# Part of the source rows of the first edge stage: picked by TensorE with one-hot products, not gathered by GpSimd

## The chip, the cores and the metric

One core of one Trainium2 chip. The metric is the device time of one execution in microseconds; the time before is a median of three runs.

## The reference, cut to what matters

3125 nodes of 64 features and 53125 edges (sorted by destination). The first layer is an attention over edges, the second an edge network. The change touches only the attention's way of fetching K and V of each edge's source node.

```python
xn = _layernorm(x, ln1_g, ln1_b)
Q = (xn @ w_q).reshape(N, H, HD); K = (xn @ w_k).reshape(N, H, HD); V = (xn @ w_v).reshape(N, H, HD)
alpha = (Q[row] * K[col]).sum(-1) / np.sqrt(HD)
a_exp = jnp.exp(alpha)
denom = jax.ops.segment_sum(a_exp, row, num_segments=N)
m = V[col] * (a_exp / (denom[row] + 1e-16))[:, :, None]
out = jax.ops.segment_sum(m, row, num_segments=N).reshape(N, DIM)
```

## The kernel before

The 53125 edges are 416 tiles of 128, four tiles to a group (G = 4), so 104 groups; they run in 13 rounds of 8 groups (RING = 8). Both edge stages go through these groups in order. Each engine has its own program, and semaphores set the order between them.

A node preamble normalizes x (in `cen`), turns it, and projects it to Q, K and V. K and V of all nodes are stored to `kv_table` in HBM, Q to `q_table`. Then comes the first edge stage. For each group b:

- GpSimd (POOL) issues four indirect DMAs (`gather`, L485), one for each tile, which fetch 128 rows of K and V into `kv[b]`. It runs up to eight groups ahead, since `kv` has eight buffers, and waits for `vals_made` of the group that used the buffer before.
- SyncE (SP) fetches the indices, the destination rows and a window of 128 rows of Q for each tile (`qwin`).
- ScalarE (ACT) makes `spread`, the one-hot of destinations by window row (L818, L824), one group ahead, and takes the exponentials twice (L840, L844).
- TensorE (PE) repeats Q by edge, one group ahead (`expand`, L600), and sums the weighted values into windows (L622) once `vals` is there.
- VectorE (DVE) makes `collect` (L1091), the product with K (L1116), its sum over a head (L1123), the weighted V (L1131), and adds the four windows of the group before into `acc` (L1106).

The second edge stage has the other split: three tiles of a group are gathered by GpSimd, and the rows of the fourth are picked by TensorE from SBUF. For this DVE makes `hot`, 25 one-hot blocks of 125 nodes by 512 edges (four groups' fourth tiles) in bf16 (`make_hot`, L1220), and PE multiplies 25 of them with the node features, split into three bf16 pieces (`embed`, L709). `repeat_sources` (L689) and `make_distance` (L898) prepare what `make_hot` compares with.

Names that the change and the prediction touch: `rounds` calls each engine's body for round 0, for a hardware loop over the rounds between, and for the last one. In `edges0` of PE the order for a group is: expand of the next group, wait for `vals_made`, sums. In `exps` of ACT it is: spread of the next group, wait for `alpha_made`, exponentials. In `edges0` of DVE it is: collect, wait for the gathered rows, product, reduction, wait for the exponential, values, window adds of the group before.

Of the kernel before, what the change touches and what calls it, by code (L numbers as in the profile page):

```python
# [20 lines left out]
BF16 = mybir.dt.bfloat16  # L21
I32 = mybir.dt.int32
ALU = mybir.AluOpType
# [7 lines left out]
P = 128  # L31
# [13 lines left out]
VD = D + H  # L45
EPS = 1e-5
# [80 lines left out]

def norm_events(n, piece):

    return sum(len(pieces) for pieces in NORMS[:n]) + piece + 1  # L130


def build(nc, x, srcg, dstT, dstrow, eaT, wqkv, wo, ff1w, ff1b, ff2w, weT, w1T, w2T, cols, rows,
          q_table, kv_table, h_table, rel_table, out):
    with ExitStack() as ctx:
# [47 lines left out]
        x1_sb = sb("x1_sb", [NP, NT, D])  # L183
# [27 lines left out]
        ident_b = sb("ident_b", [GROUPS, GROUPS], BF16)  # L211
# [15 lines left out]
        weights = ps_node[1][:, 0:G * H]  # L227

        src_rows = [ps_spare[0], ps_node[1]]

# [62 lines left out]
        hot_used = sem("hot_used")  # L293
# [8 lines left out]
        added1 = sem("added1")  # L302

# [36 lines left out]
        def _(sp):  # L340
# [49 lines left out]
            def next_inputs(r, first, last):  # L390
                if last:
                    return
                for b in range(RING):
                    group = r * RING + b

                    sp.wait_ge(kv_landed[b], 16 * G * (r + 1))
# [13 lines left out]
            for b in range(RING):  # L410
                sp.wait_ge(kv_landed[b], 16 * G * ROUNDS)
                sp.dma_start(idx[b][:, :], srcg[b]).then_inc(idx_landed[b], 16)
# [30 lines left out]
        def _(pool):  # L443
# [45 lines left out]
            def gather_kv(r, first, last):  # L489
                for b in range(RING):  # L490
                    pool.wait_ge(idx_landed[b], 16 * (r + 1))
                    if not first:

                        pool.wait_ge(vals_made, (r - 1) * RING + b + 1)
                    pool.sem_inc(gathers_begun, 1)
                    gather(b, G, kv_table[:, :], 2 * D, kv_landed)
# [36 lines left out]
        def _(pe):  # L533
# [69 lines left out]

            def edges0(r, first, last_round):
                if first:
                    expand(0, 0, True)
                for b in range(RING):
                    group = r * RING + b
                    if b + 1 < RING:
                        expand(r, b + 1, first)  # L610
                    elif not last_round:
                        expand(r + 1, 0, False)
                    if last_round and b == RING - 1:
                        keep_warm(WARM_UPS["last sums"])
# [68 lines left out]
            def repeat_sources(batch, slot, first):  # L683

                if not first:
                    pe.wait_ge(distance_made, batch - 1)
                for j in range(BATCH):
                    for k in range(2):
                        last = nc.tensor.matmul(src_rows[slot][0:NP, j * P:(j + 1) * P],  # L689
                                                ident_b[:, bass.ds(batch * BATCH + j, 1)].to_broadcast([GROUPS, NP]),  # L690
                                                src_parts[:, k, :], start=(k == 0), stop=(k == 1))
                last.then_inc(src_rows_made, 1)

            def embed(r, b, first):
# [19 lines left out]
                if b % BATCH == BATCH - 1:  # L714
                    nc.tensor.sem_inc(hot_used, 1)
# [43 lines left out]
        def _(act):  # L759
# [66 lines left out]

            def exps(r, first, last):
# [141 lines left out]
        def _(dve):  # L969
# [102 lines left out]
            nc.vector.tensor_copy(ident_b[:, :], ident[0:GROUPS, 0:GROUPS])  # L1072
# [12 lines left out]

            def make_collect(r, b, first, used, made):
# [9 lines left out]
            def add_windows(group, b, rows, was_summed, was_added, none_before):  # L1096
# [4 lines left out]
                dve.wait_ge(was_summed, group + 1)  # L1101
                for j in range(G):
                    if not (none_before and j == 0):
                        dve.wait_ge(was_added, group * G + j)
                    window = acc[0:rows, bass.ds(bases[j], P)]
                    nc.vector.tensor_tensor(window, window, ps_sum[b % 2][0:rows, j * P:(j + 1) * P],  # L1106
                                            ALU.add).then_inc(was_added, 1)

            def edges0(r, first, last_round):
                for b in range(RING):  # L1110
                    group = r * RING + b
                    make_collect(r, b, first, summed, collect_made)

                    dve.wait_ge(kv_landed[b], 16 * G * (r + 1))
# [3 lines left out]
                                            kv[b][:, :, 0:D], ALU.mult).then_inc(prod_made, 1)  # L1118
                    dve.wait_ge(prod_made, group + 1)
                    if not (first and b < 2):  # L1120
# [4 lines left out]
                                            AX.X, ALU.add).then_inc(alpha_made, 1)  # L1125

# [14 lines left out]
            add_windows(GROUPS - 1, (RING - 1) % 2, VD, summed, added, False)  # L1141
# [122 lines left out]
            dve.wait_ge(emptied_act, last_of("h1T", 1)[1])  # L1264
            dve.wait_ge(emptied_dve, last_of("h1T", 1)[2])
            link(nc.vector.tensor_copy(positions, iota_w[:, :]))

# [15 lines left out]
            def edges1(r, first, last_round):  # L1283
                for b in range(RING):
# [23 lines left out]
                    if begins and left_of:  # L1308
                        dve.wait_ge(distance_made, batch + 1)
                        dve.wait_ge(hot_used, batch - 1)  # L1310
# [76 lines left out]
```

## Time and profile before

| what | value |
|---|---|
| median of 3 runs | 1053.04 us (1051.55 to 1054.84) |
| the profiled execution's own time | 1057.14 us |
| its span | 1055.3 us |
| busy in the span | PE 825.0, DVE 741.2, ACT 454.9, POOL 721.3 us |
| granted TensorE clock, mean | 0.753 |
| first gather of the first edge stage | 46.68 us |
| last window add of that stage ends | 575.01 us |
| gathers of the second edge stage | 632.7 to 1025.6 us |

The span goes from the first to the last instruction; 1.84 us of the execution's own time lie around it. The busy shares of a whole span mix the preamble, the two edge stages and the node stages, which have different limits. TensorE's clock has two levels, 2.4 GHz (1.0) and 1.2 GHz (0.5).

### The profile page before, as it was taken

The page shows a single profiled execution, that of the slowest core. Times are in us where ns is not written, and L with a number is a line of the kernel's source. Part 1 is how long each engine was busy: PE and PEld are TensorE (multiplying, and loading weights), DVE is VectorE, ACT ScalarE, POOL GpSimd, SP SyncE. Part 2 cuts the span into 40 slices and gives each one's busy share as a digit, 9 for nine tenths or more (in the row PEclk, how much of TensorE's full clock was granted, in tenths as well). Part 3 has the DMA queues.
Part 4 walks back from the last instruction along what each step waited for, and adds up shares of the span by engine and source line. Part 5 has one row for each costly group of instructions (what it writes and reads, how often), then busy time and mean ns, then how long its engine had stood idle before and what let it go on. Part 6 is the DMA issues. An engine that isn't in the chain of part 4 may idle for free.

```text
span 1055.3 us, 24965 instructions
## 1 busy us (share of the span) xinstructions
PE 825.0 (78%) x5947; PEld 719.9 (68%) x5947; DVE 741.2 (70%) x2243; ACT 454.9 (43%) x1148; POOL 721.3 (68%) x757
## 2 busy tenths in 40 slices
PE   4566776767667667767677975999999999999988
PEld 3466766666567566766666655888877877787764
DVE  8256656665656566566654867999999999899872
ACT  3323323323333233233222335666666666666561
POOL 8177777777777777777773207777777777777760
PEclk9985555555655655555555797999999999999998
DMA  4545444444444445444521011222222222222211
GB/s 98 152 115 126 110 106 103 106 107 106 103 104 109 104 104 106 107 102 105 107 66 29 1 31 32 48 47 45 44 44 44 44 44 44 45 45 44 44 26 31
DMA packets 151772, 78.68 MB, mean 75 GB/s; under 512 B 110690, under 2 KB 138802, under 8 KB 151738
## 3 DMA queue, kind: packets, MB, share of 16 engines
q1 hardware_dynamic: 127961, 40.37, 17.3%
q0 software_dynamic: 23776, 37.91, 16.0%
q8 instruction: 14, 0.23, 0.1%
q14 instruction: 21, 0.16, 0.1%
HBM read 74.02 MB, written 4.14 MB: 74 GB/s over the span
## 4 chain that ended last, share of the span: by engine, by line
POOL 56%; issue 21%; PE 10%; DVE 8%; DMA 2%; ACT 1%; POOLq 1%; DVEq 1%; SPq 0%; ACTq 0%
POOL kv L485 56%; DVE acc L1279 2%; PE ps_edge L709 2%; DVE ff_space L1220 1%; DVE columns L1220 1%; DMA kv<-kv_table,idx 1%; PE ps_spare L576 1%; PE ps_node L576 1%; PE ps_edge L576 1%; DVE cen L995 1%; DVE stat L994 1%; PE ps_sum L637 1%; DVEq L1270 1%; DVE columns L1154 1%; PE ps_sum L668 1%
## 5 line engine op out<-in xcount | busy, mean ns | idle before, releaser
L485 POOL DMA_INDIRECT kv<-kv_table,idx x416 | 393.6, 946 | 148.2 <-issue 126.3
L485 POOL DMA_INDIRECT kv<-h_table,idx x312 | 299.0, 958 | 125.9 <-issue 94.2
L622 PE MATMUL ps_sum<-collect,vals 128*68 128x128 f32 x832 | 198.6, 418 | 156.8 <-DVE vals L1131 156.8
L622 PEld LDWEIGHTS ps_sum<-collect,vals 128*68 128x68 f32 x832 | 159.0, 224 | 176.9 <-issue 147.7
L600 PEld LDWEIGHTS ps_edge<-qwin,spread 128*128 128x128 f32 x832 | 185.0, 325 | 13.7 <-issue 13.5
L600 PE MATMUL ps_edge<-qwin,spread 128*128 128x64 f32 x832 | 183.7, 400 | 12.6 <-DMA qwin<-q_table 12.5
L840 ACT ACTIVATE ps_node<-alpha 128x16 f32<-128x16 f32 x104 | 19.5, 187 | 360.6 <-DVE alpha L1123 360.6
L1106 DVE TENSOR_TENSOR acc<-acc,ps_sum 68x128 f32 x416 | 118.2, 284 | 65.2 <-issue 22.1
L928 ACT ACTIVATE apart<-iota_w,minus_rel 128x128 bf16<-128x128 f32 x416 | 131.3, 386 | 0.0
L709 PE MATMUL ps_edge<-kv_sb,ff_space 125*128 125x192 bf16 x1300 | 117.5, 248 | 17.6 <-ACT kv_sb L909 10.7
L1279 DVE TENSOR_TENSOR acc<-acc,ps_sum 64x128 f32 x416 | 118.8, 286 | 15.7 <-PE ps_sum L735 1.3
L1116 DVE TENSOR_TENSOR prod<-ps_edge,kv 128x256 f32<-128x256 f32 x104 | 44.2, 425 | 120.7 <-DMA kv<-kv_table,idx 104.5
L709 PEld LDWEIGHTS ps_edge<-kv_sb,ff_space 125*128 125x128 bf16 x1300 | 109.3, 99 | 28.7 <-issue 11.4
L709 PE MATMUL ps_edge<-kv_sb,columns 125*128 125x192 bf16 x1300 | 115.9, 246 | 7.8 <-DVE columns L1220 7.8
L709 PEld LDWEIGHTS ps_edge<-kv_sb,columns 125*128 125x128 bf16 x1300 | 108.0, 98 | 18.1 <-DVE columns L1220 12.4
L952 ACT ACTIVATE vals<-prod 128x256 f32<-128x256 f32 x104 | 43.3, 417 | 134.9 <-DVE prod L1313 134.9
L1220 DVE TENSOR_SCALAR columns<-away 125x512 bf16<-125x512 bf16 x325 | 95.5, 299 | 3.1
L1220 DVE TENSOR_SCALAR ff_space<-away 125x512 bf16<-125x512 bf16 x325 | 93.5, 297 | 3.7 <-ACT away L898 0.8
L735 PE MATMUL ps_sum<-collect,vals 128*64 128x128 f32 x832 | 68.4, 285 | 9.5 <-ACT vals L952 9.5
L818 ACT ACTIVATE away<-drow,minus_p 128x512 bf16<-128x512 bf16 x104 | 73.5, 707 | 0.1
L1091 DVE TENSOR_TENSOR collect<-ps_node,rel 128x512 f32<-128x512 f32 x104 | 70.9, 681 | 3.4 <-issue 2.9
L702 PE MATMUL ps_edge<-weT_sb,ea 128*128 128x256 f32 x208 | 73.1, 433 | 0.0
(215 smaller groups left out, 785.2 us busy)
## 6 DMA issues: line engine op xcount, KB each, us to landing
drow<-rel_table SPq DMA_DIRECT2D x104, 128.0 KB, 3.1
qwin<-q_table SPq DMA_DIRECT2D x416, 32.0 KB
ea<-in_eaT SPq DMA_DIRECT2D x416, 16.0 KB
kv<-kv_table,idx POOLq DMA_INDIRECT x416
kv<-h_table,idx POOLq DMA_INDIRECT x312
idx<-in_srcg SPq DMA_DIRECT2D x208, 2.0 KB
out<-h_sb SPq DMA_DIRECT2D x6, 125.0 KB
kv_table<-kv_sb SPq DMA_DIRECT2D x1, 728.0 KB
```

The source lines that it names most:

```text
L485: pool.indirect_dma_start(out=kv[b][:, j, 0:width], out_offset=None, in_=table, in_offset=bass.IndirectOffsetOnAxis(ap=idx[b][:, j:j + 1], ...
L600: last = nc.tensor.matmul(ps_edge[b % 2][:, j * D:(j + 1) * D], spread[b % 2][:, j, :], qwin[b][:, j, :], start=True, stop=True)
L622: last = nc.tensor.matmul(ps_sum[b % 2][0:VD, j * P:(j + 1) * P], vals[b % 2][:, j, :], collect[b % 2][:, j, :], start=True, stop=True)
L702: nc.tensor.matmul(bank[:, PIECES3 * D:(PIECES3 + G) * D], ea[b][:, :], weT_sb[:, :], start=True, stop=True)
L709: last = nc.tensor.matmul(bank[:, 0:PIECES3 * D], hot[b // BATCH][:, t, (b % BATCH) * P:(b % BATCH + 1) * P], h_pieces[:, t, :, :].rearran ...
L735: last = nc.tensor.matmul(ps_sum[b % 2][j % 2 * D:(j % 2 + 1) * D, j * P:(j + 1) * P], vals[b % 2][:, j, 0:D], collect[b % 2][:, j, :], st ...
L818: nc.scalar.activation(away[b % 2][:, :], drow[b][:, :], ACT.Abs, bias=minus_p[:, :]).then_inc(away_made, 1)
L928: ins = nc.scalar.activation(apart[b % 2][:, j, :], iota_w[:, :], ACT.Abs, bias=minus_rel[:, bass.ds(group * G + j, 1)])
L1091: nc.vector.tensor_tensor(collect[b % 2][:, :, :], positions.unsqueeze(1).to_broadcast([P, G, P]), rel[:, bass.ds(group * G, G)].unsqueeze ...
L1106: nc.vector.tensor_tensor(window, window, ps_sum[b % 2][0:rows, j * P:(j + 1) * P], ALU.add).then_inc(was_added, 1)
L1220: ins = nc.vector.tensor_scalar(hot[slot][:, t, :], away_from[slot][0:NP, :], float(t), None, ALU.is_equal)
L1279: nc.vector.tensor_tensor(window, window, ps_sum[b % 2][half, j * P:(j + 1) * P], ALU.add).then_inc(added1, 1)
```

## The change

In three of every four groups of the first edge stage (b % 4 is 1, 2 or 3; `OWN0`) tile 3 is no longer gathered. TensorE picks the normed x of its source nodes out of SBUF by 25 one-hot products in bf16 (`pick`; x is in three bf16 pieces that lie where `kv_sb` was, once that is stored), ACT copies the result (`keep_picked`), TensorE turns it with three products with the identity, which also add the pieces (`turn`), ACT applies the norm's scale and bias (`keep_turned`), TensorE projects it to K and V (`project`), and ACT writes it into `kv[b]` (`keep_projected`). The steps of a group are spread over PE's and ACT's steps of four groups. DVE makes the one-hots, 25 of 125 x 384 in bf16 for a batch of four groups, a few after each of its instructions, two batches ahead. PE repeats the sources (`repeat_own`) and ACT makes the distances (`make_distance_own`) once in a batch. Ahead of the stage ACT and DVE split x into three pieces, DVE makes the one-hots of the first two batches, and PE and ACT fill the pipeline for groups 1 to 3. The cut diff:

```diff
+OWN0 = (1, 2, 3)
+OWN_PARTS = [range(0, 6), range(6, 12), range(12, 18), range(18, NT)]
...
+            def repeat_own(batch, first):
+                if not first:
+                    pe.wait_ge(distance_own_made, batch)
+                for i, a in enumerate(OWN0):
+                    for k in range(2):
+                        last = nc.tensor.matmul(src_rows_own[:, i * P:(i + 1) * P], ...
...
+            def pick(r, b, first, last):
+                if not is_own(b) or last and b >= RING:
+                    return
+                if own_rank(b) == 0:
+                    pe.wait_ge(hot_own_made, 2 * r + b // BATCH + 1)
+                if first and own_below(r, b) == 0:
+                    pe.wait_ge(xpiece_made, PIECES3 * len(HALVES))
+                if not (first and own_below(r, b) == 0):
+                    pe.wait_ge(picked_kept, own_below(r, b))
+                for t in range(NT):
+                    ins = nc.tensor.matmul(picked_ps, hot[...][:, t, at:at + P], h_pieces[:, t, :, :]...
...
             def edges0(r, first, last_round):                                  # PE
                 if first:
                     expand(0, 0, True)
+                    pe.wait_ge(src_parts_made, 1)
+                    for n in range(3):
+                        repeat_own(n, n == 0)
+                    for b in range(-3, 0):
+                        pick(0, b + 4, True, False)
+                        if b >= -1:
+                            project(0, b + 2, True, False)
+                        if b >= -2:
+                            turn(0, b + 3, True, False)
                 for b in range(RING):
...
+                    if b % BATCH == 1 and not last_round:
+                        repeat_own(2 * r + b // BATCH + 3, False)
+                    pick(r, b + 4, first, last_round)
+                    project(r, b + 2, first, last_round)
+                    turn(r, b + 3, first, last_round)
...
             def exps(r, first, last):                                          # ACT
                 if first:
                     make_spread(0, 0, True)
+                    act.wait_ge(kv_stored, 16 * node_dmas(PIECES))
+                    for half in range(2):
+                        split_x(0, half)
+                    for n in range(2):
+                        make_distance_own(n, n, True)
+                    for k in range(1, PIECES3):
+                        for half in range(2):
+                            split_x(k, half)
+                    make_distance_own(2, 0, False)
+                    keep_picked(0, 1, True, False)
+                    keep_turned(0, 1, True, False)
+                    keep_picked(0, 2, True, False)
                 for b in range(RING):
...
+                    if b % BATCH == 2 and not last:
+                        make_distance_own(2 * r + b // BATCH + 3, (b // BATCH + 1) % 2, False)
+                    keep_turned(r, b + 2, first, last)
+                    keep_projected(r, b + 1, first and b + 1 < RING, last)
+                    keep_picked(r, b + 3, first, last)
                     act.wait_ge(alpha_made, group + 1)
...
             def edges0(r, first, last_round):                                  # DVE
+                    parts = [] if last_round else list(OWN_PARTS[b % BATCH])
+                    if b % BATCH == 0 and parts:
+                        dve.wait_ge(distance_own_made, 2 * r + half + 3)
+                        dve.wait_ge(picked, (2 * r + half + 1) * len(OWN0))
                     make_collect(r, b, first, summed, collect_made)
+                    one_hots(1)
-                    dve.wait_ge(kv_landed[b], 16 * G * (r + 1))
+                    dve.wait_ge(kv_landed[b], 16 * pooled(b) * (r + 1))
+                    if is_own(b):
+                        dve.wait_ge(own_kept, own_below(r, b) + 1)
... product ...
+                    one_hots(1)
... reduction ...
+                    one_hots(2)
... values ...
-                        add_windows(group - 1, (b - 1) % 2, VD, summed, added, first and b == 1)
+                        add_windows0(group - 1, (b - 1) % 2, first and b == 1, one_hots)   # one_hots(1) after each add
+                    one_hots(NT)
+            dve.wait_ge(bank_filled, last_of("xnT", 1)[0] + 1)
+            for half in range(2):
+                leave_x(0, half)
+            dve.wait_ge(distance_own_made, 1)
+            make_hot_own(0, range(NT))
+            for half in range(2):
+                leave_x(1, half)
+            dve.wait_ge(distance_own_made, 2)
+            make_hot_own(1, range(NT))
```

The exponential weights move into the bank of `positions`. `ident_b` grows to 128 x 128. The copy of `positions` ahead of the second edge stage goes, and the semaphore `hot_used` gives way to `emb_made` there.

## Rows read from the trace of the kernel before

**Rows 1.** Busy time of each engine in the two edge stages, then clock and DMA share

```profile
core 0: us, PE busy (x) PEld busy (x) DVE busy (x) ACT busy (x) POOL busy (x), PEclk, DMA share, GB/s
95.00:540.00 445.00, 310.66 (x1424) 294.03 (x1424) 268.47 (x713) 140.37 (x357) 336.41 (x357) 0.53 0.46 105
...
660.00:1030.00 370.00, 345.82 (x3695) 292.35 (x3693) 334.25 (x1205) 235.35 (x624) 277.75 (x292) 1.00 0.22 43
```

**Rows 2.** Chain that ended last, by engine: the page

```profile
POOL 56%; issue 21%; PE 10%; DVE 8%; DMA 2%; ACT 1%; POOLq 1%; DVEq 1%; SPq 0%; ACTq 0%
```

**Rows 3.** Groups of instructions: count, busy us, mean ns, idle before them

```profile
L485 POOL DMA_INDIRECT kv<-kv_table,idx x416 | 393.6, 946 | 148.2 <-issue 126.3
L485 POOL DMA_INDIRECT kv<-h_table,idx x312 | 299.0, 958 | 125.9 <-issue 94.2
...
L1220 DVE TENSOR_SCALAR ff_space<-away 125x512 bf16<-125x512 bf16 x325 | 93.5, 297 | 3.7 <-ACT away L898 0.8
```

**Rows 4.** Waits, in total, times, longest

```profile
DVE prod L1116 <- DMA kv<-kv_table,idx: 104.5, 99, 2.5
```

**Rows 5.** Instructions in order of time: VectorE, one group of the first stage

```profile
348.64 0.42 DVE L1116 TENSOR_TENSOR prod<-ps_edge,kv 128x256 f32<-128x256 f32 x1 [0.88 <-DMA kv<-kv_table,idx]
349.10 0.42 DVE L1123 TENSOR_REDUCE alpha<-prod 128x16 f32<-128x256 f32 x1
349.77 0.42 DVE L1131 TENSOR_TENSOR vals<-kv,ps_node 128x256 f32<-128x256 f32 x1 [0.25 <-ACT ps_node L840]
350.42 1.53 DVE L1106 TENSOR_TENSOR acc<-acc,ps_sum 68x128 f32 x4 [0.22 <-issue]
351.87 0.68 DVE L1091 TENSOR_TENSOR collect<-ps_node,rel 128x512 f32<-128x512 f32 x1
```

**Rows 6.** The same view: VectorE, one group of the second stage

```profile
708.12 0.42 DVE L1305 TENSOR_REDUCE prod<-ps_edge 128x64 f32<-128x256 f32 x1
...
709.28 0.27 DVE L1279 TENSOR_TENSOR acc<-acc,ps_sum 64x128 f32 x1
...
711.52 0.42 DVE L1305 TENSOR_REDUCE prod<-ps_edge 128x64 f32<-128x256 f32 x1
```

**Rows 7.** The same view: TensorE, its work at either level of its clock

```profile
65.24 1.93 PE L622 MATMUL ps_sum<-collect,vals 128*68 128x128 f32 x8 [2.34 <-DVE vals L1131]
...
69.73 1.09 PE L622 MATMUL ps_sum<-collect,vals 128*68 128x128 f32 x8 [0.96 <-DVE vals L1131]
70.74 1.10 PE L600 MATMUL ps_edge<-qwin,spread 128*128 128x64 f32 x8
...
645.68 3.81 PE L709 MATMUL ps_edge<-kv_sb,ff_space 125*128 125x192 bf16 x25 [10.72 <-ACT kv_sb L909]
...
649.79 2.23 PE L709 MATMUL ps_edge<-kv_sb,ff_space 125*128 125x192 bf16 x25
```

**Rows 8.** The same view: both stages' beginnings

```profile
46.68 1.04 POOL L485 DMA_INDIRECT kv<-kv_table,idx  x1 [21.61 <-DMA kv_table<-kv_sb]
...
53.13 3.67 PE L600 MATMUL ps_edge<-qwin,spread 128*128 128x64 f32 x16 [12.49 <-DMA qwin<-q_table]
...
56.31 0.42 DVE L1131 TENSOR_TENSOR vals<-kv,ps_node 128x256 f32<-128x256 f32 x1 [0.25 <-ACT ps_node L840]
...
632.03 1.11 PE L689 MATMUL ps_spare<-src_parts,ident_b 104*125 104x128 bf16 x8 [2.04 <-ACT acc L915]
...
633.17 0.69 ACT L898 ACTIVATE away<-ps_spare,minus_first 125x512 bf16<-125x512 f32 x1 [1.20 <-PE ps_spare L689]
...
633.90 2.24 DVE L1220 TENSOR_SCALAR ff_space<-away 125x512 bf16<-125x512 bf16 x10 [0.77 <-ACT away L898]
...
634.61 1.71 ACT L909 ACTIVATE kv_sb<-x_sb 125x832 bf16<-125x832 f32 x3
```

**Rows 9.** The same view: the end of the first edge stage

```profile
565.91 0.94 POOL L485 DMA_INDIRECT kv<-kv_table,idx  x1 [0.30 <-issue]
...
570.90 0.42 DVE L1131 TENSOR_TENSOR vals<-kv,ps_node 128x256 f32<-128x256 f32 x1 [0.25 <-ACT ps_node L840]
...
573.48 1.53 DVE L1106 TENSOR_TENSOR acc<-acc,ps_sum 68x128 f32 x4 [0.48 <-PE ps_sum L622]
```

More of the change, by code:

```diff
@@ L125, in node_dmas, with is_own, own_rank, own_below @@
     return sum(len(node_cuts(ts)) - 1 for ts in pieces)
+def is_own(b):
+    return b % BATCH in OWN0
+def own_rank(b):
+    return sum(a < b % BATCH for a in OWN0)
+def own_below(r, b):
+    return (2 * r + b // BATCH) * len(OWN0) + own_rank(b)
 def norm_events(n, piece):
@@ new lines, in turn @@
+            def turn(r, b, first, last):
+                if not is_own(b) or last and b >= RING:
+                    return
+                below = own_below(r, b)
+                pe.wait_ge(picked_kept, below + 1)
+                if not (first and own_below(r, b - 1) == 0):
+                    pe.wait_ge(own_kept, own_below(r, b - 1))
+                if not (first and below == 0):
+                    pe.wait_ge(turned_kept, below)
+                for k in range(PIECES3):
+                    ins = nc.tensor.matmul(turned_ps, picked_sb[:, k * D:(k + 1) * D], ident_b[:, :],
+                                           start=(k == 0), stop=(k == PIECES3 - 1))
+                ins.then_inc(turned, 1)
@@ L604, in edges0, with project @@
+            def project(r, b, first, last):
+                if not is_own(b) or last and b >= RING:
+                    return
+                below = own_below(r, b)
+                pe.wait_ge(turned_kept, below + 1)
+                if not (first and below == 0):
+                    pe.wait_ge(own_kept, below)
+                nc.tensor.matmul(projected_ps, turned_sb, wqkv_sb[:, D:3 * D], start=True, stop=True
+                                 ).then_inc(projected, 1)
             def edges0(r, first, last_round):
@@ L825, in make_spread, with make_distance_own, split_x, keep_picked @@
                                      bias=1.0, scale=-1.0).then_inc(spread_made, 1)
+            def make_distance_own(batch, slot, first):
+                act.wait_ge(src_rows_own_made, batch + 1)
+                if not first:
+                    act.wait_ge(hot_own_made, batch - 1)
+                nc.scalar.activation(away_own[slot], src_rows_own, ACT.Identity,
+                                     bias=minus_first[0:NP, :]).then_inc(distance_own_made, 1)
+            def split_x(k, half):
+                if k:
+                    act.wait_ge(xleft_made, (k - 1) * len(HALVES) + half + 1)
+                ts = HALVES[half]
+                nc.scalar.activation(h_pieces[:, ts.start:ts.stop, k, :], sbuf_nodes(cen, ts), ACT.Copy
+                                     ).then_inc(xpiece_made, 1)
+            def keep_picked(r, b, first, last):
+                if not is_own(b) or last and b >= RING:
+                    return
+                below = own_below(r, b)
+                act.wait_ge(picked, below + 1)
+                if not (first and below == 0):
+                    act.wait_ge(turned, below)
+                nc.scalar.activation(picked_sb, picked_ps, ACT.Copy).then_inc(picked_kept, 1)
+            def keep_turned(r, b, first, last):
+                if not is_own(b) or last and b >= RING:
+                    return
+                below = own_below(r, b)
+                act.wait_ge(turned, below + 1)
+                if not (first and below == 0):
+                    act.wait_ge(projected, below)
+                nc.scalar.activation(turned_sb, turned_ps, ACT.Identity, bias=cols_sb[:, 1:2], scale=cols_sb[:, 0:1]
+                                     ).then_inc(turned_kept, 1)
+            def keep_projected(r, b, first, last):
+                if not is_own(b) or last and b >= RING:
+                    return
+                act.wait_ge(projected, own_below(r, b) + 1)
+                if not first:
+                    act.wait_ge(vals_made, r * RING + b - RING + 1)
+                nc.scalar.activation(kv[b % RING][:, POOLED, :], projected_ps, ACT.Copy).then_inc(own_kept, 1)
             def exps(r, first, last):
@@ L1083, in _, with leave_x, make_hot_own @@
             link(nc.vector.tensor_copy(positions, iota_w[:, :]))
+            def leave_x(k, half):
+                ts = HALVES[half]
+                dve.wait_ge(xpiece_made, k * len(HALVES) + half + 1)
+                nc.vector.tensor_tensor(sbuf_nodes(cen, ts), sbuf_nodes(cen, ts),
+                                        h_pieces[:, ts.start:ts.stop, k, :], ALU.subtract).then_inc(xleft_made, 1)
+            def make_hot_own(slot, parts):
+                for t in parts:
+                    ins = nc.vector.tensor_scalar(hot[slot][:, t, 0:len(OWN0) * P], away_own[slot], float(t), None,
+                                                  ALU.is_equal)
+                    if t == NT - 1:
+                        ins.then_inc(hot_own_made, 1)
             def make_collect(r, b, first, used, made):
```

78 lines of the change are left out of this document (55 added, 23 removed).

## The prediction

> **What bounds the kernel now.** I read the windows by stage first. In the first edge stage no engine is full: PE 310.7, DVE 268.5 and POOL 336.4 of 445 us; in the second DVE and PE are busy for over 90% [rows 1]. So the stages have different limits. The chain puts 56% of the span on POOL and 21% on "issue" [rows 2], and the group table shows why: a gather is 946 ns long and the idle time before nearly all of them is "issue" [rows 3]. The first stage's gathers run from 46.68 [rows 8] to 565.91 [rows 9]: 519.2 us / 415 = 1.251 us each, 5.00 us for a group of four. DVE waits for landed rows 99 times, 104.5 us in all [rows 4]. GpSimd's issue of gathers bounds this stage, and DVE is the next in line.
>
> **GpSimd.** 78 of 416 gathers go (three in a batch of four groups, 26 batches). A batch then takes 13 x 1.251 = 16.3 us, 4.07 us a group. If nothing else bound, the stage would lose up to 78 x 1.251 = 97.6 us.
>
> **VectorE without the new work.** From a group's product to its collect is 351.87 - 348.64 = 3.23 us, the collect 0.68 and a gap of 0.03 follow [rows 5]: a group needs 3.94 us even when its rows are there. That is 1.06 below 5.00 and already near GpSimd's new 4.07.
>
> **VectorE's one-hots.** A batch gets 25 of them, 6.25 a group, 384 wide. The row of before is 512 wide, 297 ns long [rows 3], but ten in a row take 2.24 us [rows 8]: (2.24 - 0.28) / 9 = 0.22 us apart, so records overlap. For 384 I take 0.19 us, between 0.16 (in proportion to width) and 0.22 (no gain). What one adds to the chain depends on where it goes. After the collect: 0.19. After the product: an instruction of this form frees the engine about 0.08 before its record ends, so 0.34 + 0.19 in place of the 0.46 to the reduction: 0.07. After the reduction two of them fill the 0.67 in which the exponential is awaited (349.10 to 349.77): 0.34 + 2 x 0.19, so 0.05. Between window adds: four adds take 1.53 [rows 5], (1.53 - 0.28) / 3 = 0.42 apart, since each waits for the one before; with a one-hot between, the second stage takes (711.52 - 709.28) / 4 = 0.56 a pair [rows 6]. That is 0.14 more, 0.11 at the narrower width; 2.25 x 0.11 = 0.25. In all 0.56 us a group: 3.94 + 0.56 = 4.50 us. Bounds: 4.35 if the one-hots hide nearly wholly, and 3.94 + 6.25 x 0.19 = 5.13 if nothing hides. The saturated second stage (3.40 us for one reduction, one product, four adds and six one-hots [rows 6], whose durations sum to 3.7) says that overlap is real, so I stay near the lower one. DVE, not GpSimd, is then the bound.
>
> Their bf16 form might also hold up GpSimd: the gathers run at 946 ns in the first stage, without one-hots, and at 958 ns in the second, with 6.25 a group [rows 3], 12 ns more. The Trainium skill ("SBUF — State Buffer", section "Who interferes with whom") states that a VectorE instruction in a two-port mode, which tensor_scalar can enter, shuts GpSimd out of a shared port pair for its whole length, and that descriptor generation starves meanwhile. By that rule each one-hot would hold up the gathers (rival 4 has the time); by the trace the sum changes by nothing.
>
> **ScalarE.** By the nearest rows (a copy 512 wide at 0.69, a split of all 1600 columns of x at 1.71 [rows 8]) three copies of 128 to 192 wide are some 0.3 each, 0.9 us in three groups of four, and a distance of 0.6 in each batch. ACT is busy 140 of 445 us [rows 1], 1.6 a group; it goes to 2.4 of 4.5. Behind these copies stand the exponentials, and DVE waits for those: PE's pick would have to come over 2 us late before they delay DVE. I cost ACT at nothing while PE keeps up.
>
> **TensorE.** Its time depends on its clock. Four sums take 1.93 us at 1.2 GHz and 1.09 at 2.4; an expand 3.67 / 2 = 1.83 [rows 8] and 1.10; 25 picks 3.81 (mostly at the low level) and 2.23 [rows 7]. Turn is three bf16 products (1.11 / 8 = 0.14 each at the low level, half at the high), project two records like those of a sum (0.24 or 0.14 each). An own group is thus 8.5 low and 4.9 high, a group without pick 3.8 or 2.2, the repeated sources of a batch 0.8 or 0.4. A batch: 30.0 low (7.5 a group), 17.3 high (4.33 a group). The stage now runs at 0.53, though PE is 70% busy [rows 1], because PE idles for vals in each group; the second stage, 93% busy, has 1.0. In the new stage PE is saturated at the low level, which is what preceded each rise (65.24 to 68.8 busy, then sums at 1.09 [rows 7]); at the high level it idles only in the group without pick, some 2 us. So it holds the high level most of the time and falls at times: with 0.15 of the time low PE needs 1 / (0.85 / 4.33 + 0.15 / 7.5) = 4.62. PE and DVE bind nearly equally; I take 4.60 us a group, with 4.37 to 5.05 as the forecast's own band.
>
> **The start.** Here the change adds time that nothing covers. Values of group 0 begin at 56.31, set by the Q windows' landing, after which expand runs at 53.13 [rows 8]. The new fill queues behind that expand on PE: expand(0) to 54.96; six repeats 0.84 to 55.8; distance, ACT, to 56.5; 25 one-hots x 0.19 to 61.2; x's second piece subtracted on DVE, two of about 1.0, to 63.2; third piece on ACT to 64.1. Now the pick of group 1 (3.8) to 68.0, copy 68.5, pick 2 (2.2), turn, copies to 71.8, pick 3 to 74.0. DVE waits for that third pick ahead of its first collect: 0.68, a one-hot, product and reduction give alpha at 76; ACT by then has its keeps and a table load behind it, so values of group 0 begin near 77.0. That is 20.7 us late. If the picks run faster or overlap better it is 15, if slower 25. GpSimd runs on meanwhile: its eight buffers last 26 + 6 gathers, near to 79, so it is no later than DVE.
>
> **The sum.** The stage ends at 77.0 + 96 groups x 4.60 (rounds 0 to 11) + 7 x 3.94 for the last round, which makes no one-hots, + 4.1 from the last values to the last add (573.48 + 1.53 - 570.90 [rows 9]) = 550.3 us. Before: 575.0. So -24.7 us. The lost waits for the last landing are in it. The second stage is the same; the copy of `positions` dropped ahead of it (0.3 us on DVE) lies under ACT's split, for which the first pick there waits 10.72 us [rows 7], and would be worth 0.3 if it did not. SP keeps its order: its index loads wait for three landings, not four, and nobody waits for SP. The profiled execution took 1057.14 (span 1055.3), so 1032.4; it is 4.1 above the median of the runs, so the median should be 1028. Break-even is at (575.0 - 108.7) / 96 = 4.86 us a group.
>
> **Rivals.**
> 1. *TensorE's clock falls in every batch and takes the bound* (the slower side). If PE drops in each group without pick and is at the low level for 0.4 of the time, it needs 1 / (0.6 / 4.33 + 0.4 / 7.5) = 5.21 us a group: end at 608.9, +33.9, 1087. It decides from 0.26 of the time at the low level on. For it: the stage now sits at 0.53, and a gap of 2.3 us stood ahead of the slow sums at 65.24 [rows 7]. Against it: a late PE does not idle. At the low level throughout it would be 7.5 us a group and about 1307, which needs a saturated PE that never rises; [rows 7] speak against it. Chances 0.15 and 0.02.
> 2. *The one-hots do not hide on DVE*: 5.13 us a group, end 601.2, +26.2, 1079. For it: more waits between DVE's instructions than in the second stage. Against it: [rows 6]. Chance 0.11.
> 3. *GpSimd stays the bound*, everything else hides: 4.07 a group, end 499.4, -75.6, 977. It needs DVE at its bare 3.94 and PE always high. Chance 0.04.
> 4. *One-hots shut GpSimd out*: each for its 0.26 us, 6.25 x 0.26 = 1.63 on top of 4.07, 5.70 a group, +81, 1134. [rows 3] speak against it. Chance 0.02.
> The main forecast has 0.66.
>
> **How the numbers follow.** The forecast's own band, 4.37 to 5.05 us a group, is 1006 to 1072; the range of 8 in 10 reaches up over rival 2 and part of rival 1 and leaves out rivals 3 and 4: 1004 to 1080. A change within 0.3% (3 us, what a measurement of this kernel can tell from none) needs 4.83 to 4.89 a group: 0.07. Faster: 0.04 from rival 3 and 0.57 of the main forecast, 0.61. Slower: 0.30 from rivals 1, 2 and 4 and 0.02 from the top of the main forecast, 0.32.
>
> **What would show it.** The gathers' gap before them named by DVE's values, not "issue", and GpSimd some 90% as busy as it could be. DVE over 90% busy in the stage with groups 4.6 us apart. First values near 77. PE's granted clock from 0.53 to 0.8 or more. The last round at about 3.9 us a group. It is wrong if product waits for `own_kept` (TensorE and ScalarE late), if values wait for the exponential for more than 0.3 us in many groups, or if the start costs over 25 us.

## Result: 989.4 us, 6% faster, and two and a half times the forecast gain

The changed kernel's median is 989.41 us (984.91 to 991.01, 4 runs) against 1053.55 in the same runs: a ratio of 0.9386 (95% interval 0.935 to 0.9422). The forecast was 1028 with 1004 to 1080 as its range, so the direction was right, and the gain of 64 us was not the 25 that were forecast. Run again on another chip beside the kernel before, it came to 990.08, ratio 0.9418 (0.9391 to 0.9445).

The profiled execution's span fell from 1055.3 to 986.3 us, by 69.0. First the windows of the profile after, with the same columns as [rows 1]; this stage lies between 80 and 490 us, the second edge stage between 600 and 980.

```profile
80.00:490.00 410.00, 398.76 (x3945) 368.11 (x3943) 372.06 (x1374) 223.74 (x636) 301.58 (x314) 1.00 0.49 111
...
600.00:980.00 380.00, 356.71 (x3669) 294.42 (x3667) 331.36 (x1190) 232.85 (x615) 270.89 (x286) 0.99 0.21 42
```

In the stage TensorE went from 70% to 97% busy and from a granted clock of 0.53 to 1.00, VectorE from 60% to 91%. GpSimd is no busier than before (74% and 76%). The second stage is as it was. The chain that ended last was POOL's for 56% before [rows 2] and is now shared:

```profile
DVE 35%; issue 21%; POOL 21%; PE 14%; DVEq 5%; ACT 2%; DMA 1%; SPq 1%; POOLq 1%; ACTq 0%
```

VectorE in one group of the changed kernel, from collect to collect (start, duration), which answers to [rows 5]:

```profile
253.55 0.68 DVE L1279 TENSOR_TENSOR collect<-ps_node,rel 128x512 f32<-128x512 f32 x1
254.15 0.25 DVE L1269 TENSOR_SCALAR ff_space<-x_space 125x384 bf16<-125x384 bf16 x1
254.32 0.41 DVE L1320 TENSOR_TENSOR prod<-ps_edge,kv 128x256 f32<-128x256 f32 x1
254.65 0.25 DVE L1269 TENSOR_SCALAR ff_space<-x_space 125x384 bf16<-125x384 bf16 x1
254.82 0.41 DVE L1328 TENSOR_REDUCE alpha<-prod 128x16 f32<-128x256 f32 x1
255.15 0.41 DVE L1269 TENSOR_SCALAR ff_space<-x_space 125x384 bf16<-125x384 bf16 x2
255.48 0.42 DVE L1337 TENSOR_TENSOR vals<-kv,ps_node 128x256 f32<-128x256 f32 x1
256.12 0.28 DVE L1294 TENSOR_TENSOR acc<-acc,ps_sum 68x128 f32 x1 [0.22 <-issue]
256.32 0.25 DVE L1269 TENSOR_SCALAR ff_space<-x_space 125x384 bf16<-125x384 bf16 x1
256.53 0.28 DVE L1294 TENSOR_TENSOR acc<-acc,ps_sum 68x128 f32 x1
256.74 0.25 DVE L1269 TENSOR_SCALAR ff_space<-x_space 125x384 bf16<-125x384 bf16 x1
256.95 0.28 DVE L1294 TENSOR_TENSOR acc<-acc,ps_sum 68x128 f32 x1
257.15 0.25 DVE L1269 TENSOR_SCALAR ff_space<-x_space 125x384 bf16<-125x384 bf16 x1
257.37 0.28 DVE L1294 TENSOR_TENSOR acc<-acc,ps_sum 68x128 f32 x1
257.75 0.69 DVE L1279 TENSOR_TENSOR collect<-ps_node,rel 128x512 f32<-128x512 f32 x1
```

In this group no wait for rows is left, and none for the exponential. Seven one-hots stand in the group, yet it takes 257.75 - 253.55 = 4.20 us. Between window adds they cost nothing: the adds start 0.41 to 0.42 apart (256.12, 256.53, 256.95, 257.37), as they did with nothing between them [rows 5].

The stage's two ends: the first values, the values of group 96 (the first of the last round), the last values, the last adds.

```profile
75.62 0.42 DVE L1337 TENSOR_TENSOR vals<-kv,ps_node 128x256 f32<-128x256 f32 x1 [0.92 <-ACT ps_node L1013]
...
476.85 0.42 DVE L1337 TENSOR_TENSOR vals<-kv,ps_node 128x256 f32<-128x256 f32 x1 [0.25 <-ACT ps_node L1013]
...
503.12 0.42 DVE L1337 TENSOR_TENSOR vals<-kv,ps_node 128x256 f32<-128x256 f32 x1 [0.25 <-ACT ps_node L1013]
...
505.52 1.53 DVE L1294 TENSOR_TENSOR acc<-acc,ps_sum 68x128 f32 x4 [0.30 <-DVE acc L1294]
```

The last add ends at 507.05, where it ended at 575.01 [rows 9]: 68.0 of the 69.0 us. A group takes (476.85 - 75.62) / 96 = 4.18 us in rounds 0 to 11 and (503.12 - 476.85) / 7 = 3.75 in the last.

### The profile page after: what moved, and what is told of

It reads as the page before. It is cut to its first block, busy times and chain, and to the rows that moved or that the text cites. A ratio compares the mean times of both kernels' runs of the same rounds, so it can differ in the third digit from the quotient of the medians.

```text
span 986.3 us, 31634 instructions
## 1 busy us (share of the span) xinstructions
PE 886.5 (90%) x8449; PEld 768.3 (78%) x8449; DVE 831.2 (84%) x2896; ACT 535.2 (54%) x1415; POOL 657.6 (67%) x679
## 4 chain that ended last, share of the span: by engine, by line
DVE 35%; issue 21%; POOL 21%; PE 14%; DVEq 5%; ACT 2%; DMA 1%; SPq 1%; POOLq 1%; ACTq 0%
POOL kv L527 21%; DVE acc L1294 6%; DVE ff_space L1269 5%; DVE columns L1269 5%; DVE alpha L1328 4%; DVE prod L1320 3%; DVE acc L1491 2%; PE ps_spare L670 2%; DVE ff_space L1436 2%; DVEq L1286 2%; DVE vals L1337 1%; PE ps_edge L821 1%; DVE columns L1436 1%; PE ps_edge L642 1%; DVE collect L1279 1%
## 5 line engine op out<-in xcount | busy, mean ns | idle before, releaser
L527 POOL DMA_INDIRECT kv<-kv_table,idx x338 | 329.8, 976 | 122.9 <-issue 97.6
L734 PE MATMUL ps_sum<-collect,vals 128*68 128x128 f32 x832 | 113.3, 279 | 16.3 <-DVE vals L1337 16.3
L642 PE MATMUL ps_edge<-qwin,spread 128*128 128x64 f32 x832 | 106.8, 272 | 13.4 <-DMA qwin<-q_table 13.2
L642 PEld LDWEIGHTS ps_edge<-qwin,spread 128*128 128x128 f32 x832 | 102.3, 194 | 14.5 <-issue 13.4
L734 PEld LDWEIGHTS ps_sum<-collect,vals 128*68 128x68 f32 x832 | 88.7, 139 | 28.9 <-issue 14.5
L670 PE MATMUL ps_spare<-kv_sb,ff_space 125*128 125x192 bf16 x975 | 89.4, 250 | 6.8 <-ACT kv_sb L950 5.6
L670 PEld LDWEIGHTS ps_spare<-kv_sb,ff_space 125*128 125x128 bf16 x975 | 83.3, 101 | 7.8 <-issue 5.7
L1269 DVE TENSOR_SCALAR ff_space<-x_space 125x384 bf16<-125x384 bf16 x325 | 81.8, 270 | 7.3 <-ACT x_space L942 7.3
L670 PE MATMUL ps_spare<-kv_sb,columns 125*128 125x192 bf16 x975 | 87.8, 247 | 0.0
```

The costliest lines, as they stand in the source:

```text
L527: pool.indirect_dma_start(out=kv[b][:, j, 0:width], out_offset=None, in_=table, in_offset=bass.IndirectOffsetOnAxis(ap=idx[b][:, j:j + 1], ...
L642: last = nc.tensor.matmul(ps_edge[b % 2][:, j * D:(j + 1) * D], spread[b % 2][:, j, :], qwin[b][:, j, :], start=True, stop=True)
L670: ins = nc.tensor.matmul(picked_ps, hot[b // BATCH % 2][:, t, at:at + P], h_pieces[:, t, :, :].rearrange("p k d -> p (k d)"), start=(t == ...
L1269: ins = nc.vector.tensor_scalar(hot[slot][:, t, 0:len(OWN0) * P], away_own[slot], float(t), None, ALU.is_equal)
```

## Experiments

Periods are taken from each profile as (last values - first values) / 103, the values of the first stage being one instruction a group: 4.996 us before, 4.150 in the changed kernel, 4.175 in its second profile (experiment 6). For rounds 0 to 11 alone the two profiles give 4.18 and (477.33 - 73.58) / 96 = 4.21, so 0.03 is what two profiles of one kernel differ by. Times of a single run scatter by 3 to 4 us, and GpSimd's first gather alone moved between 42.0 and 47.3 us from profile to profile, so the periods decide.

**1. One-hots left out, with TensorE's work kept.**

```diff
-                    parts = [] if last_round else list(OWN_PARTS[b % BATCH])
-                    if b % BATCH == 0 and parts:
+                    parts = [] if last_round or b % BATCH != BATCH - 1 else [NT - 1]
+                    if b % BATCH == 0 and not last_round:
```

One of a batch's 25 one-hots stays.

> Leaves out 24 of the 25 one-hots that VectorE makes for each batch inside the stage (the two batches made ahead of the stage stay and are used again), so the picked rows are not those of the sources. The changed kernel needs 4.18 us a group. Theory A (VectorE's own chain of instructions binds, TensorE and GpSimd are close behind): without the one-hots VectorE needs 3.75 to 3.8, and the next limit shows, GpSimd's 13 gathers (13 x 1.251 / 4 = 4.07) or TensorE's work (about 4.1): 4.07 to 4.12 us a group, 6 to 11 us off the whole. Theory B (TensorE, busy for 97% of the stage, binds): 4.18 stays, nothing changes in the time. By the prediction's price of 0.56 us a group for the one-hots, VectorE alone would fall to 3.94 and the same next limits would show. The gathers' mean duration, 976 ns in the changed kernel, returns to 946 ns if the one-hots are what lengthens it.

Measured: 973.99 us, period 4.019. The windows of 90 to 470 us say what binds:

```profile
90.00:470.00 380.00, 380.00 (x3776) 352.03 (x3775) 281.11 (x778) 220.33 (x615) 285.12 (x303) 1.00 0.52 116
```

TensorE is busy for 380.00 of 380 us. Its own floor is thus 4.02 to 4.03 us a group, and it was not what held the changed kernel at 4.15 to 4.18. Theory B falls. The period is below the 4.07 that I expected, for GpSimd does not bind here: its first gather is 31 us ahead of VectorE's first values (44.3 and 75.3), and VectorE never waits for rows in this window.

**2. Five products in a pick, not 25, one-hots kept.**

```diff
-                for t in range(NT):
+                for t in range(5):
                     ins = nc.tensor.matmul(picked_ps, ...
...
-                                           start=(t == 0), stop=(t == NT - 1))
+                                           start=(t == 0), stop=(t == 4))
```

> TensorE multiplies 5 one-hot blocks in place of 25 in each pick (the other 20 are left out, so the picked rows are wrong for most edges); 1.3 us of TensorE work a group goes at the high clock. Theory A (VectorE binds): the period stays at 4.18 us a group, as long as the clock holds. Theory B (TensorE binds): it falls to GpSimd's 4.07 to 4.11. On the clock: TensorE then idles over 1 us a group as in the kernel before, so the granted clock falls from 1.00 to 0.55 to 0.8, and expand and sums (3.8 us at the low level) may take the bound: up to 4.4.

Measured: 984.2 us, period 4.126; in rounds 0 to 11 (471.78 - 73.1) / 96 = 4.153 against 4.18 and 4.21. The 20 products that are gone cost at most 0.03 to 0.05 us a group, hardly more than two profiles of one kernel differ by.

```profile
90.00:470.00 380.00, 318.68 (x2275) 281.19 (x2275) 347.47 (x1298) 205.67 (x592) 288.48 (x301) 0.83 0.51 115
```

TensorE is down to 84% busy, its clock to a mean of 0.83 (some stretches at 1.2 GHz, the others at 2.4), and VectorE is as busy as before (347 of 380). The period stays. With experiment 1 this shows that VectorE's chain of instructions binds (theory A).

**3. Both left out.** The edits of 1 and 2 together.

> Both at once: 24 of 25 one-hots and 20 of 25 products of each pick are left out. Theory A: GpSimd's gathers are what is left, 13 x 1.251 / 4 = 4.07 us a group, with the idle time ahead of a gather named by issue and the product waiting for landed rows; 10 us below the changed kernel. If TensorE's clock falls and binds, 4.2 to 4.5. The gathers' mean is 946 ns.

Measured: 961.95 us, period 3.931, in rounds 0 to 11 (450.07 - 71.6) / 96 = 3.942, not the 4.07 of GpSimd that I expected. First the gathers, then VectorE's values (duration min/median/max, first and last start):

```profile
L527 POOL DMA_INDIRECT kv<-kv_table,idx x338: 940/944/1579, 46.1 to 468.5; - x169
...
L1337 DVE TENSOR_TENSOR vals<-kv,ps_node x104: 420/421/422, 71.6 to 476.5; 128x256 f32<-128x256 f32 x104
```

The gathers run at (468.5 - 46.1) / 337 = 1.253 us, but they began 25 us ahead of the values, and in 104 groups that lead shrinks to 8 us (468.5 and 476.5). A producer with a lead need not be as fast as its consumer over a finite stage. From 3 to 2 the 24 one-hots of a batch cost 4.153 - 3.942 = 0.21 us a group.

The 3.942 looks like the bare 3.94 of the prediction, but is put together otherwise. A collect after a round's turn, and a group without any one-hot:

```profile
258.63 0.69 DVE L1279 TENSOR_TENSOR collect<-ps_node,rel 128x512 f32<-128x512 f32 x1 [0.56 <-issue]
...
262.47 0.68 DVE L1279 TENSOR_TENSOR collect<-ps_node,rel 128x512 f32<-128x512 f32 x1
263.07 0.41 DVE L1320 TENSOR_TENSOR prod<-ps_edge,kv 128x256 f32<-128x256 f32 x1
263.51 0.42 DVE L1328 TENSOR_REDUCE alpha<-prod 128x16 f32<-128x256 f32 x1
264.19 0.42 DVE L1337 TENSOR_TENSOR vals<-kv,ps_node 128x256 f32<-128x256 f32 x1 [0.25 <-issue]
264.83 1.54 DVE L1294 TENSOR_TENSOR acc<-acc,ps_sum 68x128 f32 x4 [0.22 <-issue]
266.28 0.68 DVE L1279 TENSOR_TENSOR collect<-ps_node,rel 128x512 f32<-128x512 f32 x1
```

From collect to collect this is 3.81 us. The product starts 0.60 after the collect, not 0.71, since nothing is awaited between them. The mean comes to 3.94 by what is not in each group: a late collect where a round (0.56) or a batch (0.18 in the mean) begins, some 0.09 us a group, and the one-hot that is left, 0.05.

**4. One-hots of 512 columns.**

```diff
-                    ins = nc.vector.tensor_scalar(hot[slot][:, t, 0:len(OWN0) * P], away_own[slot], float(t), None,
+                    ins = nc.vector.tensor_scalar(hot[slot][:, t, :], away_wide[slot], float(t), None,
```

> Every one-hot is 512 wide in place of 384 (the last 128 columns are not used), all else the same. Theory A: each costs VectorE 0.217 in place of 0.17 us back to back, 6.25 x 0.047 = 0.29 us a group, 4.47, so +28 us in the stage and +2 in the start, if none of it hides; if the ones between window adds behave as in the second stage (0.56 a pair in place of 0.42) the 2.25 pairs alone cost 0.32 and the rest 0.19, 4.69, +49 us. Theory B: 4.18 stays, +2 us of the start.

Measured: 1000.32 us, period (511.9 - 75.7) / 103 = 4.235. The 128 columns more are set to -1 ahead and used by nobody. Only 0.06 to 0.09 us a group more, where 0.29 to 0.5 were expected. Two of its window adds with a one-hot between:

```profile
252.94 0.28 DVE L1298 TENSOR_TENSOR acc<-acc,ps_sum 68x128 f32 x1 [0.16 <-issue]
253.15 0.28 DVE L1273 TENSOR_SCALAR ff_space<-x_space 125x512 bf16<-125x512 bf16 x1
253.36 0.28 DVE L1298 TENSOR_TENSOR acc<-acc,ps_sum 68x128 f32 x1
```

The pair takes 253.36 - 252.94 = 0.42, as at 384 columns. So width is not why a pair took 0.56 in the second stage.

**5. Another order of the start.** TensorE repeats the sources ahead of `expand(0)`; the first one-hots come ahead of the subtractions.

```diff
                 if first:
-                    expand(0, 0, True)
                     pe.wait_ge(src_parts_made, 1)
                     for n in range(3):
                         repeat_own(n, n == 0)
+                    expand(0, 0, True)
...
+                    for n in range(2):
+                        make_distance_own(n, n, True)
                     make_spread(0, 0, True)
                     act.wait_ge(kv_stored, 16 * node_dmas(PIECES))
                     for half in range(2):
                         split_x(0, half)
-                    for n in range(2):
-                        make_distance_own(n, n, True)
...
+            dve.wait_ge(distance_own_made, 1)
+            make_hot_own(0, range(NT))
             for half in range(2):
                 leave_x(0, half)
-            dve.wait_ge(distance_own_made, 1)
-            make_hot_own(0, range(NT))
```

> The start in another order, nothing left out: TensorE repeats the sources ahead of expand(0), so they no longer wait for the Q windows; ScalarE makes the first two distances ahead of its wait for the stored K and V; VectorE makes the first batch's one-hots ahead of the first subtraction. In the changed kernel the first pick begins at 61.88 us and group 0's values at 75.62. If the start is the serial chain that the prediction wrote down (repeats, distance, 25 one-hots, subtraction, third piece, pick), the first pick begins at 53 to 55 and the values of group 0 near 67 to 69, and the whole is 6 to 9 us below the changed kernel. Rival: GpSimd's gathers, which run since 44.44, bind over the stage as a whole (338 x 1.27 = 429 us), so an earlier start only makes VectorE wait for landed rows: less than 3 us gained.

Measured: a median of 980.24 us (976.52 to 981.43, 5 runs), ratio 0.9312 (0.9288 to 0.9337) to the kernel before, against 990.08 for the changed kernel on the same chip, a little more than the 6 to 9 us expected. Its first pick begins at 55.26 (61.88 in the changed kernel), though Q's windows landed 3 us later in this profile, and the values at 68.27:

```profile
43.33 4.31 DVE L1269 TENSOR_SCALAR ff_space<-x_space 125x384 bf16<-125x384 bf16 x25 [0.58 <-ACT x_space L942]
...
53.53 1.94 PE L642 MATMUL ps_edge<-qwin,spread 128*128 128x64 f32 x8 [7.81 <-DMA qwin<-q_table]
...
55.26 3.96 PE L670 MATMUL ps_spare<-kv_sb,ff_space 125*128 125x192 bf16 x25
...
68.27 0.42 DVE L1337 TENSOR_TENSOR vals<-kv,ps_node 128x256 f32<-128x256 f32 x1 [0.94 <-ACT ps_node L1013]
```

This version beats both kernels. Its first values come 7.4 us earlier than the changed kernel's 75.62, and 5.3 earlier than the 73.58 of the profile of experiment 6; its period of 4.142 is within what two profiles of one kernel differ by. So 5 to 7 of the 9.8 us are seen in the start, and the rival (GpSimd binds, the start is worth nothing) falls. What each of the three moves gives was not tried.

**6. The changed kernel again**, as control.

> The changed kernel as it is, beside the one with the other start on the same chip: 984 to 991 us.

Measured: a median of 990.08 us (985.76 to 993.51, 6 runs), within the 984 to 991 expected.

**7. One-hots in a row.** All of a group's follow its window adds.

```diff
                     make_collect(r, b, first, summed, collect_made)
-                    one_hots(1)
... product, -one_hots(1), reduction, -one_hots(2), values ...
-                        add_windows0(group - 1, (b - 1) % 2, first and b == 1, one_hots)
+                        add_windows0(group - 1, (b - 1) % 2, first and b == 1, lambda count: None)
                     one_hots(NT)
```

> All one-hots of a group are made in a row behind its window adds, none between VectorE's other instructions; nothing is left out. Theory A (they cost little because they run in gaps in which VectorE waits for its own results anyway): without gaps each costs its 0.17 us of the back-to-back row, 6.25 x 0.17 = 1.06 us on a base of 3.94, near 5.0 us a group, +75 to +85 us, about as slow as the kernel before plus its later start. Theory B (VectorE has slack behind TensorE): 4.2 to 4.4, under +20 us.

Measured: 1057.46 us, period 4.830 (5.0 expected). The whole gain is gone.

```profile
251.83 1.53 DVE L1294 TENSOR_TENSOR acc<-acc,ps_sum 68x128 f32 x4 [0.22 <-issue]
253.29 1.09 DVE L1269 TENSOR_SCALAR columns<-x_space 125x384 bf16<-125x384 bf16 x6
254.30 0.68 DVE L1279 TENSOR_TENSOR collect<-ps_node,rel 128x512 f32<-128x512 f32 x1
```

Six one-hots in a row take 254.30 - 253.29 = 1.01 us, 0.17 each, and the group is 3.82 + 1.01 = 4.83. Spread through the group, 24 of 25 cost 0.21. And the row does one thing more (windows 90 to 470 us; mean ns after the comma):

```profile
L527 POOL DMA_INDIRECT kv<-kv_table,idx x255 | 300.3, 1178 | 80.6 <-issue 60.4 <-DVE vals L1334 20.2
```

A gather takes 1178 ns in the mean, where it took 946 before [rows 3]. In the changed kernel's own middle it is 962 (973 in experiment 6), without one-hots (experiment 1) 944. The longer gathers are not what made the time, though: GpSimd alone would need (300.3 + 60.4) / 255 x 13 / 4 = 4.60 us a group, VectorE never waits for rows in this window, and GpSimd waits 20.2 us for VectorE's values.

**8. GpSimd's gathers kept, all new work done too.**

```diff
+            def gather_extra(b):
+                pool.indirect_dma_start(out=kv_extra[b][:, :], ..., in_=kv_table[:, :], ...).then_inc(kv_landed[b], 16)
                     gather(b, pooled(b), kv_table[:, :], 2 * D, kv_landed)
+                    if is_own(b):
+                        gather_extra(b)
...
-                    dve.wait_ge(kv_landed[b], 16 * pooled(b) * (r + 1))
+                    dve.wait_ge(kv_landed[b], 16 * G * (r + 1))
```

`kv_extra` is read by nobody; SyncE's waits for landed rows change as VectorE's does.

> GpSimd gathers the fourth tile of every group as before, in the picked groups into a buffer that nobody reads, and TensorE, ScalarE and VectorE do all the new work too. If the gain is GpSimd's 78 gathers and nothing else, the stage is bound by 416 x 1.25 to 1.28 us again and ends at 566 to 580: the whole at 1045 to 1070 us, with the start's 20 us hidden, since the gathers run from the same moment. If something else in the change made the stage faster (the clock at 1.00), it stays under 1030. [...]

Measured: 1060.74 us, period 4.881, last values at 575.2 (570.90 before), granted clock 0.93 between 90 and 470 us. The product waits for landed rows again:

```profile
L1328 DVE TENSOR_TENSOR prod<-ps_edge,kv 128x256 f32<-128x256 f32 x79 | 33.3, 421 | 41.0 <-DMA kv_extra<-kv_table,idx 33.7 <-PE ps_edge L650 3.6 <-DMA kv<-kv_table,idx 3.4
```

The gain hangs on GpSimd's 78 gathers. A granted clock of 0.93, where it was 0.53, gains nothing by itself.

**9 and 10. Why the second stage's pair misled.** Nine makes each window add of the second stage wait for the one just before it. Ten does that and keeps all four, and TensorE's sums that they add, on partitions 0 to 63.

```diff
-                    if not (none_before and j < 2):
-                        dve.wait_ge(added1, group * G + j - 1)
-                    half = slice(j % 2 * D, (j % 2 + 1) * D)
+                    if not (none_before and j == 0):
+                        dve.wait_ge(added1, group * G + j)
+                    half = slice(0, D)                                  # in ten alone
...
-                        last = nc.tensor.matmul(ps_sum[b % 2][j % 2 * D:(j % 2 + 1) * D, j * P:(j + 1) * P],
+                        last = nc.tensor.matmul(ps_sum[b % 2][0:D, j * P:(j + 1) * P],      # in ten alone
```

> Second edge stage only: each window add waits for the add just before it, as in the first stage, not for the one before that; nothing is left out. There a pair of add and one-hot takes 0.56 us, in the first stage of the changed kernel 0.42. If the wait's form makes the difference, the pair falls to 0.42 to 0.45 and VectorE idles in that stage; GpSimd's 312 gathers bind it, so the time stays within 3 us of the changed kernel's 988. If not, the pair stays at 0.56 or grows.

> Second edge stage only: as the one before, and all four sums and adds use partitions 0 to 63, not in turn the lower and the upper 64; nothing is left out, since both halves are summed later. If the change of half from add to add is what costs 0.14 us in a pair, the pair falls to 0.42 here and not in the one before. TensorE's eight sum products can no longer lie beside each other and take up to 0.3 us more a group. The whole stays within 5 us of 988.

Measured: 987.16 us, with pairs as before; and 1013.95. VectorE in nine, then in ten:

```profile
700.96 0.28 DVE L1491 TENSOR_TENSOR acc<-acc,ps_sum 64x128 f32 x1
...
701.46 0.29 DVE L1491 TENSOR_TENSOR acc<-acc,ps_sum 64x128 f32 x1
...
702.09 0.28 DVE L1491 TENSOR_TENSOR acc<-acc,ps_sum 64x128 f32 x1
...
654.02 0.28 DVE L1491 TENSOR_TENSOR acc<-acc,ps_sum 64x128 f32 x1
654.23 0.28 DVE L1436 TENSOR_SCALAR ff_space<-away 125x512 bf16<-125x512 bf16 x1
654.43 0.28 DVE L1491 TENSOR_TENSOR acc<-acc,ps_sum 64x128 f32 x1
```

In nine the two pairs take 0.50 and 0.63, in the mean the 0.56 of before; in ten the pair is 0.41. Taking the lower and the upper 64 partitions in turn costs VectorE 0.14 us a pair; the form of the wait costs nothing. Ten is still 26 us slower than the changed kernel, where within 5 us were expected: TensorE is then busy for 335.82 of 340 us between 600 and 940, where it was 320.70, and binds. A group's eight sum products took 0.66 us on both halves (34.9 us for 424 between 700 and 900) and take 1.09 on the lower alone.

## Why the prediction was wrong

The prediction put the stage at 77.0 + 96 x 4.60 + 27.6 + 4.1 = 550.3. It was 75.6 + 96 x 4.18 + 26.3 + 3.9 = 507.05. Of the 43.2 us between them 40.4 are the period, 1.4 the start, the rest the last round. The outcome lies between the main forecast and rival 3 (4.07 us a group, 977 us), which had a chance of 0.04.

- **GpSimd's bound, 78 gathers off, VectorE next**: right (experiments 8 and 2).
- **VectorE's base of 3.94**: the number was met (3.942, experiment 3) by luck. The step from collect to product was counted as the collect's whole record and a gap, 0.71; where nothing is awaited it is 0.60, and the bare group 3.81. What filled the difference stands nowhere in the prediction: the late collects at a round's or a batch's beginning, 0.09 us a group, and experiment 3's own one-hot. In the last round the period was 3.75.
- **The one-hots, 0.56 us a group: the step that failed.** They cost 0.21 (experiments 2 and 3), 0.26 with the one that experiment 3 keeps. 0.25 of the 0.56 stood on the pair of 0.56 us of [rows 6], carried over from the second stage. That row mixes in a cost of its own: its adds change partition halves, the first stage's do not (experiment 10). In the first stage the 0.42 from add to add is a wait for the add before, long enough for a one-hot, so between adds they are free: 0 in place of 0.25. The other places were priced about right: after the collect 0.17 for 0.19 (0.60 to 0.77), after product and reduction together some 0.1 for 0.12. So VectorE was at 4.15 to 4.18 and not at 4.50.
- **TensorE's 0.10 on top: mis-sized.** It costs 0.03 to 0.05. Its floor is 4.02 to 4.03 and not 4.33, since summed record durations count overlap twice: sums to expand are 0.93 apart with records of 1.09.

```profile
252.84 1.09 PE L734 MATMUL ps_sum<-collect,vals 128*68 128x128 f32 x8
253.77 1.00 PE L642 MATMUL ps_edge<-qwin,spread 128*128 128x64 f32 x8
```

On the clock the prediction had the right direction and was too cautious: the granted clock from 80 to 490 us was 1.00, so the share at the low level was nil, not 0.15.

- **The start, 20.7 us**: near in its sum (75.62 for 77.0) and right in its chain (reordering it in experiment 5 brought the values forward by 5 to 7 us). Part of the match is luck: in this profile the Q windows let expand(0) begin at 50.58, 2.55 us earlier than in the one before [rows 8]. From expand(0) to the first values it was 3.2 us before and is 25.0 now, so the new work cost 21.9 us, not 20.7. One piece was mis-sized: the first 25 one-hots took 5.24 us, not 4.7.
- **The sign that did not come**: GpSimd's gaps were to be named by VectorE's values. They still read "issue" (86.6 of 92.7 us between 90 and 470 us): at 380 / 300 x 13 / 4 = 4.12 us a group GpSimd is only just faster than VectorE.
- **Rival 4, one-hots shut GpSimd out**: not as priced (16 ns a gather, not 1.63 us a group), yet real. While the second row of 25 one-hots of the start ran (60.78 to 65.08) one gather took 5.01 us. It also goes the other way: beside the first row the gathers kept their 0.94 us, and the same 25 one-hots took 5.24 us and not 4.30 (4.31 in experiment 5, where the first gather began only as they ended).

```profile
53.81 5.24 DVE L1269 TENSOR_SCALAR ff_space<-x_space 125x384 bf16<-125x384 bf16 x25 [7.30 <-ACT x_space L942]
...
56.44 0.94 POOL L527 DMA_INDIRECT kv<-kv_table,idx  x1 [0.30 <-issue]
...
60.19 5.01 POOL L527 DMA_INDIRECT kv<-kv_table,idx  x1 [0.30 <-issue]
60.78 4.30 DVE L1269 TENSOR_SCALAR columns<-x_space 125x384 bf16<-125x384 bf16 x25
```

The Trainium skill ("SBUF — State Buffer", section "Who interferes with whom") has VectorE's two-port instructions and GpSimd exclude each other for a whole instruction. The trace agrees for rows of one-hots (5.01 us, and 1178 ns in the mean in experiment 7), and shows little of it when other instructions stand between them (962 ns). That the one-hots run in a two-port mode no run here shows. I had dismissed it by a mean of 958 ns that came from a stage where they are spread out.

## What to carry to other kernels

Price an added instruction by the gap that it goes into, not by its length: here 24 one-hots in a batch of four groups cost 0.21 us a group in gaps, and six in a row cost a group 1.01. A pair's spacing may be carried from one stage to another only if its instructions lie on the partitions in the same way; here that was worth 0.14 us a pair. Take each step of a chain from start to start, and from a place where nothing is awaited: that corrects TensorE's 4.33 to 4.03 and VectorE's collect-to-product step from 0.71 to 0.60. A sum that meets the measured number may still have two wrong terms in it; compare term by term.

## What the runs showed of the hardware

- VectorE: an add on partitions 64 to 127 in turn with one on 0 to 63, a bf16 one-hot between, takes 0.14 us a pair more than both on 0 to 63 (0.56 against 0.41 to 0.42, experiments 9 and 10).
- TensorE: with the sums of 64 rows on the lower half alone, not in turn on both, a group's eight sum products take 1.09 us and not 0.66, and the whole 26 us more (spans of 1012.1 and 986.3).
- One-hots in a row lengthen the gathers from 946 to 1178 ns in the mean, one of them to 5 us; spread out, to 962. Gathers lengthen a row of 25 one-hots from 4.30 to 5.24 us.
- TensorE's mean granted clock in the first stage: 0.53 before [rows 1], 1.00 in the changed kernel, 0.83 and 0.92 in experiments 2 and 3, where it had less to do.
